# Scaling of the weights to be quantised moved from VectorE to GpSimd in grouped attention

### Which function is being tuned?

```python
# grouped attention: 32 heads of 32, 8 key/value heads
scores = jnp.einsum('bhqd,bhkd->bhqk', q, k) * scale
probs = jax.nn.softmax(scores, axis=-1)
out = jnp.einsum('bhqk,bhkd->bhqd', probs, v)
return out.transpose(0, 2, 1, 3).reshape(b, sq, DIM) @ Wo
...
# the weights of the feed forward, 8192x1024 and 1024x4096, rounded to 4 bits
def quantize_weight(w):
    scale = jnp.maximum(jnp.max(jnp.abs(w), axis=-1, keepdims=True) / QMAX, 1e-08)
    return jnp.clip(jnp.round(w / scale), -8.0, 7.0) * scale
```

### What was edited?

The four multiplications of 128x1024 leave VectorE. GpSimd does them behind its four products of the probabilities in the steps 2, 5 and 7 of a batch, each slab raising a semaphore, and VectorE waits for a slab's semaphore before it rounds it. GpSimd's loop also runs through the eight steps ahead of the first batch, in which the first three units are quantised.

```diff
--- before.py
+++ after.py
@@ -1645,6 +1645,7 @@
         raw_loaded = [s_.sem(f"raw_loaded{i}") for i in range(2)]
         code_stored = [s_.sem(f"code_stored{i}") for i in range(2)]
         raw_free, code_ready, code_turned = s_.sem("raw_free"), s_.sem("code_ready"), s_.sem("code_turned")
+        rscale_ready, raw_scaled = s_.sem("rscale_ready"), s_.sem("raw_scaled")
         norm = Norm(s_, 1)
         x_loaded = [s_.sem(f"x_loaded{i}") for i in range(2)]
         x_stored = [s_.sem(f"x_stored{i}") for i in range(2)]
@@ -1952,11 +1953,24 @@
 
         @block.gpsimd
         def _(pool):
-            for g in range(N):
-                pool.wait_ge(sum_ready, g + 1)
-                for j in range(4):
-                    pool.tensor_scalar(pr[:, g % 2, j, :], pr[:, g % 2, j, :], rsum[:, g % 2, j:j + 1], 1.0, ALU.mult, ALU.mult)\
-                        .then_inc(probs_ready, 1)
+            def multiplied(u):
+                slot, m = u % 2, 4 if u % 3 < 2 else 1
+                pool.wait_ge(rscale_ready, u + 1)
+                for i in range(4):
+                    w = raw[:, slot, i * D:(i + 1) * D]
+                    pool.tensor_scalar(w, w, rscale[:, slot, i % m:i % m + 1], MAGIC, ALU.mult, ALU.add).then_inc(raw_scaled, 1)
+
+            for g in range(BEGIN, N):
+                if g >= 0:
+                    pool.wait_ge(sum_ready, g + 1)
+                    for j in range(4):
+                        pool.tensor_scalar(pr[:, g % 2, j, :], pr[:, g % 2, j, :], rsum[:, g % 2, j:j + 1], 1.0, ALU.mult, ALU.mult)\
+                            .then_inc(probs_ready, 1)
+                b, r = g // QUADS, g % QUADS
+                if r in (2, 5, 7):
+                    u = 3 * b + {2: 3, 5: 4, 7: 5}[r]
+                    if 0 <= u < UNITS:
+                        multiplied(u)
 
         @block.vector
         def _(dve):
@@ -1980,13 +1994,10 @@
                 dve.tensor_scalar(sc, sc, 1e-8, None, ALU.max)
                 dve.drain()
                 dve.reciprocal(rs, sc)
-                dve.drain()
-                for i in range(4):
-                    w = raw[:, slot, i * D:(i + 1) * D]
-                    dve.tensor_scalar(w, w, rscale[:, slot, i % m:i % m + 1], MAGIC, ALU.mult, ALU.add)
-                dve.drain()
+                dve.drain().then_inc(rscale_ready, 1)
 
             def rounding(u, i):
+                dve.wait_ge(raw_scaled, 4 * u + i + 1)
                 dve.tensor_scalar(code[:, u % 2, i * D:(i + 1) * D], raw[:, u % 2, i * D:(i + 1) * D], MAGIC, 7.0, ALU.subtract, ALU.min, saturate=False)
                 if i == 3:
                     dve.drain().then_inc(raw_free, 1)
```

### What does the profiler show before the change?

The page is one execution under the profiler, slowest core; times in us unless marked ns, Lnnn a source line. Parts: engine busy times, 40 slices in busy tenths (PEclk is TensorE's granted clock), DMA queues, the critical chain, the costliest instruction groups (busy, mean ns, idle before and its releaser), DMA issues. The chain is left out here.

```text
span 2970.4 us, 50445 instructions
## 1 busy us (share of the span) xinstructions
PE 2681.3 (90%) x18990; PEld 1856.6 (63%) x18994; DVE 1951.3 (66%) x3482; ACT 1071.0 (36%) x2425; POOL 451.2 (15%) x514
## 2 busy tenths in 40 slices
PE   7999999999998489997878999999877999878898
PEld 4665665766755288885645555555557888656664
DVE  5546546455452877665667878778637888967774
ACT  2433433333323333321323444444435555312222
POOL 0110101101101210000002222222212332300000
PEclk9999999999999789997878999999989999988999
DMA  6110101101100655555374445555160001434421
GB/s 261 49 35 14 36 13 48 36 13 48 36 6 18 241 164 138 149 149 163 115 226 140 146 142 160 167 161 147 43 214 16 23 23 44 121 122 178 172 89 38
DMA packets 153848, 304.70 MB, mean 103 GB/s; under 512 B 84017, under 2 KB 107217, under 8 KB 144137
## 3 DMA queue, kind: packets, MB, share of 16 engines
q1 hardware_dynamic: 127144, 229.90, 24.0%
q0 software_dynamic: 19376, 57.14, 6.5%
q10 hardware_dynamic: 7120, 15.01, 1.8%
HBM read 246.37 MB, written 43.04 MB: 97 GB/s over the span
## 5 line engine op out<-in xcount | busy, mean ns | idle before, releaser
L1958 POOL TENSOR_SCALAR grouped_probs<-grouped_probs,grouped_rsum 112x375 f32<-112x375 f32 x256 | 159.4, 640 | 623.7 <-DVE grouped_rsum L2009 623.7
L1572 DVE TENSOR_REDUCE latent_nmax<-bank 112x1 f32<-112x487 f32 x128 | 85.1, 665 | 246.7 <-PE bank L1437 239.2
L2214 PE MATMUL bank<-ffn_qT,gather_whole 128*128 128x128 bf16 x3584 | 209.3, 221 | 17.9 <-DVE ffn_gs L2458 6.7
L2214 PEld LDWEIGHTS bank<-ffn_qT,gather_whole 128*128 128x128 fp8e4 x3584 | 205.4, 99 | 22.6 <-issue 21.3
L1920 ACT ACTIVATE grouped_probs<-bank,grouped_nmax 112x375 f32<-112x375 f32 x256 | 143.1, 572 | 135.0 <-DVE grouped_nmax L2005 135.0
L1360 POOL TENSOR_SCALAR latent_probs<-latent_probs,latent_rsum 112x487 f32<-112x487 f32 x128 | 87.8, 686 | 637.7 <-DVE latent_rsum L1577 637.7
L1397 PEld LDWEIGHTS bank<-latent_hT,latent_wq 128*128 128x128 f32 x1536 | 175.3, 192 | 7.3 <-issue 7.1
L1397 PE MATMUL bank<-latent_hT,latent_wq 128*128 128x112 f32 x1536 | 175.1, 275 | 0.0
L2397 POOL TENSOR_TENSOR ffn_h<-ffn_sl,ffn_us 128x512 f32<-128x512 f32 x56 | 126.3, 2257 | 282.3 <-ACTq L2340 282.3
L1375 PE MATMUL bank<-latent_wv,latent_hT 128*125 128x384 f32 (+1 forms) x512 | 168.7, 491 | 0.0
L1426 PE MATMUL bank<-latent_wo,latent_oT 128*112 128x512 f32 x384 | 167.4, 592 | 0.0
(11 more groups left out here) (417 smaller groups left out, 5457.5 us busy)
## 6 DMA issues: line engine op xcount, KB each, us to landing
grouped_raw<-L_weights SPq DMA_DIRECT2D x24, 2048.0 KB, 8.5
points_spread<-numbers SPq DMA_DIRECT2D x16, 912.0 KB
codes<-grouped_flip SPq DMA_DIRECT2D x24, 512.0 KB, 2.6
latent_hT<-ctxT SPq DMA_DIRECT2D x8, 1500.0 KB
plain_ctxT<-ctxT POOLq DMA_DIRECT2D x8, 1500.0 KB
plain_ctx<-ctx POOLq DMA_DIRECT2D x8, 1500.0 KB
grouped_ctx<-ctxT SPq DMA_DIRECT2D x8, 1500.0 KB, 7.7
gather_whole<-numbers SPq DMA_DIRECT2D x12, 912.0 KB
```

The source lines that it names most:

```text
L1958: pool.tensor_scalar(pr[:, g % 2, j, :], pr[:, g % 2, j, :], rsum[:, g % 2, j:j + 1], 1.0, ALU.mult, ALU.mult)\
L2214: mm = pe.matmul(ahead.tile(t)[:, i * P:(i + 1) * P], wgu[:, u0 + f // 4, c:c + 2 * P - 1:2], qT[:, k, :], start=(k == 0), stop=(k == KC - 1))
```

### What were the times without the change?

| | before |
|---|---|
| time of the profiled execution | 2972.02 us |
| its span | 2970.4 us |
| TensorE busy, whole span | 2681.3 us (90%) |
| VectorE busy, whole span | 1951.3 us (66%) |
| GpSimd busy, whole span | 451.2 us (15%) |
| 1700 to 1780 us: TensorE, VectorE, GpSimd busy | 75.91, 63.63, 20.09 us |
| 1700 to 1780 us: granted TensorE clock | 1.00 |

### What happened to the run time?

The edit hardly moved the run time (-0.49%).

| | before | after |
|---|---|---|
| median, 14 runs each | 2965.24 us (2954.92 to 2974.70) | 2951.26 us (2946.33 to 2957.91) |
| ratio, 95% interval | | 0.9951 (0.9941 to 0.9962) |
| span of the profiled execution | 2970.4 us | 2949.4 us |
| VectorE busy, whole span | 1951.3 us | 1892.4 us |
| GpSimd busy, whole span | 451.2 us | 565.7 us |

The kernel became 0.5% faster, 14.0 us by the medians. The two profiled executions lie 21.0 us apart. To see how much of that is the change, the span is cut at four instructions of TensorE that both traces have: the stage's first matmul, the turning behind the 0.35 us wait at the end of the first and of the seventh batch, and the start of the last output projection.

A forecast was written before the change was run, and what follows sets the result against it. TensorE was taken to bound the stage, so only its idle time could be won: 12.8, 4.4 and about 2.7 us, sum 20 us, less 1 us for friction, giving 2944 us, between 2934 and 2958.

The forecast's parts named there:

- TensorE bounds the stage, so only its idle time counts: Steady window 1700 to 1780 us: TensorE was busy 75.91 of 80 us, so only its idle time can be won.
- Both waits go: TensorE's waits for copies vanish: 2.14 us in the first step, six batches, 12.8 us; 0.63 in the fourth, seven, 4.4.
- The last batch gives 2.7 us: In the last batch, TensorE's 5.95 us wait was to give about 2.7 us.
- The start of the stage gives nothing: Start of the stage, where VectorE waited for stores: no gain was counted.
- Nothing else comes to stand ahead of the maxima: VectorE's list ahead of the next step's maxima: taken to start 2.7 us earlier, with no other wait counted.
- GpSimd needs 1.6 us for a slab: GpSimd's scaling: 1024 elements estimated at 1.6 us by width, 6.4 us for four, ending before TensorE turns the probabilities.
- 1 us off for friction between the two engines: VectorE and GpSimd working together stretch single operations; 1 us was taken off for that and other friction.
- The rival, GpSimd at 3 us a slab and late probabilities,: GpSimd beside VectorE: probabilities late in first and fourth steps, net loss 2.6 us in seven batches, 2981 us; no own chance.

### Why was the prediction right, and where it missed?

The kernel took 2951.26 us, 14.0 us less than the 2965.24 of the kernel before beside it. It was forecast at 2944 us, 18.7 below the 2962.68 known then, with a range from 2934 to 2958: direction and range held, the sum was too large. Of its three outcomes "faster by over 0.5%" had been given the most, 0.62; the measured 0.49% by the ratio lies just within "within 0.5%", which had 0.32.

**Main cause.** VectorE's scaling, 2.74 us, stood straight ahead of the next step's maxima in the third, sixth and eighth of a batch's eight steps. TensorE has to have the copies of turned probabilities that VectorE makes later in that step, so it idled 2.14 us in each batch's first step and 0.63 us in its fourth. On GpSimd the same scaling delays nothing. With the wait for stores out of the way too, every batch took 75.8 us in place of 79.1: 3.3 us, or 19.8 us over six batches. With only the eighth step's unit on GpSimd the 2.14 us went; with only the two others, the 0.63 us went and the 2.14 stayed. In the changed kernel as it was timed that wait for stores took 9.3 of the 19.8 us back.

**TensorE bounds the stage, so only its idle time counts: right.** VectorE was relieved of 7.3 us a batch (63.4 to 56.1) and the batch gained 3.3 at best.

**Both waits go: right.** They are in no steady batch of the changed kernel. The fourth step's was counted in seven batches, but the traces have it in six; and a wait costs somewhat more than its idle time, since 2.77 us of waits were worth 3.3 us: TensorE's busy time too was 74.99 us in batches with both waits, 74.72 with one and 74.47 with none.

**The last batch gives 2.7 us: right.** Its 5.95 us wait became 3.18. The stretch became 3.64 us shorter.

**The start of the stage gives nothing: right.** It took 125.98 us against 125.50. VectorE waits there for stores, 8.54 and 4.41 us after the change and 8.00 and 1.36 before it. Moving that wait made it 9.8 us shorter.

**Nothing else comes to stand ahead of the maxima: wrong, and the step that failed.** The prediction followed GpSimd's new work and the first slab's scaling, but not the other waits in VectorE's own list. Ahead of a unit's maxima VectorE waits for the codes and scales of the unit two before to be stored. That store was done 18.96 us behind the rounding; VectorE came 19.26 us behind it before the change and would have come 16.95 us behind it after. The slack, about 0.3 us, was smaller than the gain of 2.31. In five of six steady batches TensorE then idled 0.93 to 2.24 us in the third step, and these five took 9.3 us more in all than five times 75.78 us. With the wait for the store moved to the rounding (and four slots for the scales, so that the maxima don't need it), those 9.3 us came back and the kernel took 2923.0 us; the same move in the kernel before left its six batches at 479.95 us, against 477.57.

**The clock: not in the prediction.** Two of the six batches of before took 1.56 us more, at a granted clock of 0.98; in one of them the 6.16 us right behind the 2.14 us of idling were at 0.72, which mixes the levels 2.4 and 1.2 GHz (busy times of TensorE, its weight loads, VectorE, ScalarE and GpSimd, then the granted clock, in the kernel before):

```profile
1625.70:1627.84 2.14, 0.00 (x0) 0.00 (x0) 1.67 (x5) 1.32 (x6) 0.48 (x1) 1.00 0.95 361
1627.84:1634.00 6.16, 6.16 (x43) 3.29 (x44) 3.79 (x9) 1.76 (x5) 2.34 (x4) 0.72 1.24 246
```

The changed kernel has 1.00 in all six, which makes 3.1 us. So the 13.59 us by which the six batches became shorter are made up of 19.8 us of waits and 3.1 us of clock, less 9.3 us for the store. The 3.1 us were luck for the forecast: all six batches of before had the same 2.14 us of idling, and four kept a clock of 1.00. Nor is it shown that the change took the falls away, since with only the eighth step's unit on GpSimd one batch had 0.98 as well.

**GpSimd needs 1.6 us for a slab: mis-sized, without effect.** The estimate stretched the 592 ns of 375 elements by width, 1.58 ns an element. A slab took 1118 ns in the median (VectorE: 748), which is 0.81 ns for each further element. In the Trainium skill, GPSIMD Engine Reference, section Elementwise — side-by-side cycle accounting, loops of up to two operations take 1.03 cycles an element; at the 1.2 GHz that it reckons with that is an estimated 0.86 ns. The trace comes close and lies a little below, and the 0.81 ns measured are what counts here.

**1 us off for friction between the two engines: the friction is there, but off the path.** The rounding took 6.1 us more over its 96 instructions, single ones 0.94 us in place of 0.68 while GpSimd worked, 1.61 at the longest; in the batches of 75.8 us GpSimd worked beside VectorE just as long, 34.1 us of each. By the Trainium skill, SBUF — State Buffer, section Who interferes with whom, an instruction of VectorE in a mode with two ports and one of GpSimd shut each other out, and a reduction does not. The trace agrees as far as it goes: the longest rounding is 0.93 us over its usual 0.68, less than one slab of GpSimd (1.12), and the maxima kept their 1.91 us beside GpSimd. In which mode the rounding ran, no view shows.

**The rival, GpSimd at 3 us a slab and late probabilities,** did not come about in the steady batches: in a batch's first step the probabilities were ready at 1700.69 (1697.97 and 2.72 us), and TensorE waited for GpSimd in none of them. Only at the start of the stage is there a trace of it. TensorE's wait for GpSimd's first probabilities, before and after:

```profile
1550.95 2.02 PE L1851 MATMUL bank<-const_ident,grouped_probs 112*125 112x112 f32 x8 [1.41 <-POOL grouped_probs L1958]
```

```profile
1543.87 3.20 PE L1852 MATMUL bank<-const_ident,grouped_probs 112*125 112x112 f32 x12 [3.04 <-POOL grouped_probs L1967]
```

They stood behind 5.26 us of scaling there; with only the two other units on GpSimd, not the eighth step's, that wait was 1.40 us. And in the steps ahead of the first batch VectorE's rounding waited for GpSimd's slabs three times, 3.5 us together, where the prediction had it wait for nothing. The start of the stage as a whole took 0.5 us longer.

Beyond the stage, 4.3 us of the 21.0 between the two profiled executions (5.94 less 1.69) belong to parts that the change doesn't touch.

### What carries over to other kernels?

When work leaves an engine's list, go down that list to the next wait that was satisfied "just in time" and work out by how much: here 18.96 us against 19.26. What a gain has over that slack is lost again there until the next wait is moved as well; here that was 9.3 of 19.8 us. And a wait belongs ahead of the instruction that overwrites the buffer: one that stood a whole step early for the sake of 16 bytes a partition of scales cost 9.3 us in the steady batches and 9.8 us at the start of the stage.

### What had not been expected of the hardware

The issue of a transpose of one unit's codes took 10.5 to 12.3 us where a context load of 1500 KB had been issued between the weight load and it (15 batches: five each of the kernel before, the changed one and the one with the store wait moved). It took 7.25 to 8.15 us in the one batch of each kernel where there was none, and 6.6 to 8.6 us at the other transposes behind a weight load alone. The last two of the stage, with no weight load near them, took 1.3 to 1.9 us. The queue is held for that time, and the stores of codes and scales are issued only behind it. No experiment took the context load away; this is read from the traces.
